# One query copy a tile earlier, a value product over two tiles, output blocks placed anew and partly read by ScalarE

## What was changed

1. A group's first half: output blocks in tiles 2 and 3 are read by ScalarE into `o_scaled` and added by GpSimd, in place of one VectorE instruction. The one in tile 2 of unit 3 goes to `PROJ`, no longer to the bank of keys and values, and the query quarter there goes ahead of it.
2. Second half: blocks in tiles 0 to 3 are 1, 1, 2, 2 (before 2, 0, 2, 2). In tile 3 the `PROJ` block comes ahead of the `CTX` block.
3. The value product of second-half units: its left side was two parts in tile 0, and is one part in tile 0 and one in tile 1 (not for the last two units).
4. ScalarE's copy of a query's first quarter stands in its iteration of tile 0, not of tile 1, where the quarter is issued early.

```diff
 def block_slots(g, u, t):
 
-    if g + 1 < NKV and u < HPG:
-        return {2: [("KV", "DVE")], 3: [("CTX", "DVE")]}.get(t, [])
     if u < HPG:
-        return {2: [("PROJ", "DVE")], 3: [("CTX", "DVE")]}.get(t, [])
+        spare = "KV" if g + 1 < NKV and u + 1 < HPG else "PROJ"
+        return {2: [(spare, "ACT")], 3: [("CTX", "ACT")]}.get(t, [])
     if g + 1 == NKV and u == UNITS - 1:
-        return {1: [("PROJ", "DVE")], 3: [("CTX", "DVE"), ("PROJ", "DVE")]}.get(t, [])
-    if t == 1:
-        return [("PROJ", "DVE"), ("PROJ", "DVE")] if g + 1 == NKV and u == UNITS - 3 else []
-    return [("CTX" if t == 3 else "PROJ", "DVE"), ("PROJ", "DVE")]
+        return {1: [("PROJ", "DVE")], 3: [("PROJ", "DVE"), ("CTX", "DVE")]}.get(t, [])
+    if t == 3:
+        return [("PROJ", "DVE"), ("CTX", "DVE")]
+    more = t == 2 or (g + 1 == NKV and u == UNITS - 3)
+    return [("PROJ", "DVE")] * (2 if more else 1)
@@ pv_parts
-            return {first: [(0, 0, half - 1), (0, half - 1, 2 * half - 2)], 2: [(1, 0, half), (1, half, 2 * half)]}.get(t, [])
+            left, right = [(0, 0, half - 1), (0, half - 1, 2 * half - 2)], [(1, 0, half), (1, half, 2 * half)]
+            if half == TPB and unit + 2 < NU:
+                return {0: left[:1], 1: left[1:], 2: right}.get(t, [])
+            return {first: left, 2: right}.get(t, [])
@@ ScalarE, iteration n
-                if t == 1 and unit + AHEAD_Q < NU:
+                if t == 1 and unit + AHEAD_Q < NU and not early_query(n - 1):
                     q_first_part(unit + AHEAD_Q, PROJ)
...
                 if t == 0 and unit + 1 < NU:
                     q_hi(unit + 1)
+                if t == 0 and unit + AHEAD_Q < NU and early_query(n):
+                    q_first_part(unit + AHEAD_Q, PROJ)
@@ TensorE, iteration n
+                between = len(parts) > 1 and len(blocks) > 1
                 for k, (side, j0, j1) in enumerate(parts):
-                    if k and len(blocks) > 1:
+                    if k and between:
                         out_block_at(n, blocks[0][0], blocks[0][1])
...
-                for k, bank, _ in blocks[1 if parts and len(blocks) > 1 else 0:]:
+                for k, bank, _ in blocks[1 if between else 0:]:
                     out_block_at(n, k, bank)
```

## The program it belongs to

```python
def _dequant_matmul(x, qw, scales):
    w = (qw.astype(jnp.float32) - ZERO) * jnp.repeat(scales, GS, axis=0)
    return x @ w
...
h = _layernorm(x, axis=-1) * (1 + ca) + sa
q, k, v = ...            # _dequant_matmul, then rope on q and k
scores = jnp.einsum('bhqd,bhkd->bhqk', q, k) / math.sqrt(HD)
attn = softmax(where(causal, scores, min))
ctx = jnp.einsum('bhqk,bhkd->bhqd', attn, v)
x = x + ga * _dequant_matmul(ctx, qw_o, scales_o)
h = _layernorm(x, axis=-1) * (1 + cb) + sb
x = x + gb * (silu(h @ W_gate.T) * (h @ W_up.T)) @ W_down.T
```

## Where the time went without the edit

| what | value |
|---|---|
| median of three runs | 1330.39 us |
| profiled execution's own time | 1327.86 us |
| its span | 1326.0 us |
| mean granted clock of TensorE | 0.967 |
| busy TensorE / VectorE / ScalarE / GpSimd | 1152.6 / 995.4 / 607.7 / 624.7 us |
| share of the span | 87% / 75% / 46% / 47% |
| ScalarE's copy of a query's first quarter, 128x512 from PSUM | 679 to 699 ns |

### Profiler output for the unedited kernel

One profiled execution on the slowest core, in us unless ns is written; L12 is line 12 of the kernel. 1 busy time (PEld: TensorE's weight loads), 2 busy tenths in 40 slices (PEclk: granted clock), 3 DMA queues, 4 the chain that ended last, 5 costly groups with the idle time before them and its releaser, 6 DMA issues. The chain is left out here.

```text
span 1326.0 us, 19659 instructions
## 1 busy us (share of the span) xinstructions
PE 1152.6 (87%) x6624; PEld 951.0 (72%) x6624; DVE 995.4 (75%) x1676; ACT 607.7 (46%) x1324; POOL 624.7 (47%) x476
## 2 busy tenths in 40 slices
PE   3688999799979997999799979998988698699997
PEld 2467777677767776777677767776776577578786
DVE  6878779777977797779777977797789778654444
ACT  2356456445644564456445644564445355324121
POOL 2667447544755475537553755365445433411100
PEclk9789999999999999999999999999999799899999
DMA  5222112211221122112111221122123110122222
GB/s 199 64 73 89 49 41 73 64 48 41 73 64 49 40 71 64 51 40 71 60 54 40 69 61 56 41 58 61 51 88 112 48 54 11 56 72 71 72 72 87
DMA packets 46270, 84.80 MB, mean 64 GB/s; under 512 B 7308, under 2 KB 7564, under 8 KB 46172
## 3 DMA queue, kind: packets, MB, share of 16 engines
q1 hardware_dynamic: 46172, 83.55, 20.9%
HBM read 60.33 MB, written 2.23 MB: 47 GB/s over the span
## 5 line engine op out<-in xcount | busy, mean ns | idle before, releaser
L769 ACT CAST pT_hi<-ps 128x512 fp32r<-128x512 f32 (+3 forms) x384 | 172.1, 483 | 346.8 <-PE ps L1275 346.2
L892 DVE SCALAR_TENSOR_TENSOR acc<-ps,s_cols,acc 128x512 f32<-128x512 f32 x250 | 183.9, 747 | 120.2 <-PE ps L1349 120.2
L774 ACT ACTIVATE probs<-ps,neg_max 128x256 f32<-128x256 f32 (+7 forms) x256 | 192.3, 751 | 98.6 <-DVE neg_max L950 97.0
L945 DVE TENSOR_TENSOR pT_lo<-ps,pT_hi 128x512 fp32r<-128x512 f32 (+3 forms) x384 | 200.9, 551 | 31.3 <-ACT pT_hi L769 26.6
L950 DVE TENSOR_REDUCE neg_max<-ps 128x1 f32<-128x256 f32 (+7 forms) x256 | 190.2, 743 | 21.9 <-PE ps L1266 21.7
L1314 PE MATMUL ps<-pT_hi,v_hi 128*128 128x256 f32 x640 | 193.2, 302 | 3.0 <-DVE acc L892 1.8
L1316 PE MATMUL ps<-pT_hi,v_lo 128*128 128x256 f32 x640 | 182.0, 284 | 0.0
L1315 PE MATMUL ps<-pT_lo,v_hi 128*128 128x256 f32 x640 | 181.8, 284 | 0.0
L1275 PE MATMUL ps<-ident,probs 128*128 128x128 f32 x1152 | 169.7, 275 | 1.1 <-DVE pT_lo L945 1.0
L1238 PE MATMUL ps<-hT_hi,wq 128*128 128x512 f32 x256 | 122.6, 479 | 48.9 <-DVE acc L892 19.2
L1348 PE MATMUL ps<-ctx_hi,wo 128*128 128x512 f32 x256 | 115.8, 453 | 54.3 <-ACT q_raw L742 40.9
(11 more groups left out here) (193 smaller groups left out, 2390.4 us busy)
## 6 DMA issues: line engine op xcount, KB each, us to landing
w_int<-in_wjobs SPq DMA_DIRECT2D x80, 256.0 KB, 2.5
gates<-q_raw SPq DMA_DIRECT2D x128, 128.0 KB, 2.3
z<-r_scratch SPq DMA_DIRECT2D x63, 256.0 KB, 3.4
raw<-in_ffn SPq DMA_DIRECT2D x28, 384.0 KB, 2.9
k_sined<-k_raw SPq DMA_DIRECT2D x32, 128.0 KB, 2.3
pT_hi_place<-in_x SPq DMA_DIRECT2D x3, 1024.0 KB, 10.1
out<-acc SPq DMA_DIRECT2D x8, 256.0 KB, 3.3
ctx_hi_place<-in_wmod SPq DMA_DIRECT2D x1, 1024.0 KB, 5.4
```

The source lines that it names most:

```text
L769: act.copy(turned_parts(n, j0, nj)[0], chunk_view(n, c, nj)).then_inc(turn_hi, 1)
L774: act.activation(probs_view(n), scores_view(n), ACT.Exp, bias=neg_max[:, n % 2:n % 2 + 1], scale=-1.0, accum_out=row_sum[:, unit % 2, t:t ...
L892: dve.scalar_tensor_tensor(out=out_sums(k), in0=bank, scalar=out_scale(k), in1=out_sums(k), op0=ALU.mult, op1=ALU.add).then_inc(block_summ ...
L945: dve.tensor_tensor(lo, chunk_view(n, c, nj), f32(hi), ALU.subtract).then_inc(turn_lo, 1)
```

## Measured

Faster: a run takes 3.7% less time than it did.

| | before | after |
|---|---|---|
| median | 1330.01 us (4 runs, 1326.76 to 1331.08) | 1279.76 us (4 runs, 1278.51 to 1282.77) |
| span of the profiled execution | 1326.0 us | 1276.7 us |
| mean granted clock of TensorE | 0.967 | 0.971 |
| busy TensorE / VectorE / ScalarE / GpSimd | 1152.6 / 995.4 / 607.7 / 624.7 us | 1144.1 / 974.9 / 633.5 / 715.7 us |

The ratio is 0.9629, with a 95% interval of 0.9604 to 0.9654: the kernel became 50 us faster.

The account below looks back on a forecast made before the run. TensorE was taken to bound the attention, with about 13.6 us idle a group to win. Terms of -35, -9, -8 and +20 us sum to -32: 1330 becomes 1298 us, 8 times in 10 between 1276 and 1322.

Parts of the forecast that it names:

- The query's copy: Output block in tile 0 of second-half units: its 40.9 us wait for ScalarE's copy falls to about 6, -35 us.
- Unit 3's bank: Unit 3's output block leaves the bank that unit 4's scores need: about -9 of 10.1 us.
- New waits for PROJ: Second half: quarters of tiles 1 and 2 newly wait about 0.6 us for VectorE's block sums, +20 us net.
- Relief of VectorE in the first half: First half: eight sums, 6.0 us a group, leave VectorE for ScalarE and GpSimd; -1 us a group, -8 us.
- The strongest way to slower: Units 1 and 2: GpSimd delivers rotated keys and queries late, 64 us of waits, about 1362 us; chance of slower 0.10.

## Afterwards

### Why the prediction was right in its direction and its range, and wrong in three of its four terms

The prediction was 1298 us, 32 us less than before; 1279.8 us were measured, 50 us less, inside the range of 1276 to 1322, 4 us above its lower end. That it lies inside is in part luck: one term was set 16 us too small, and two others were wrong by 31 and 30 us in opposite directions. It added four terms. (A group, one of eight, has units 0 to 3 as its first half and 4 to 7 as its second; a unit has four tiles, each with one iteration in every engine's program order. `PROJ` is the PSUM bank that query quarters and output blocks share.)

**The query's copy: forecast -35 us, measured -51 us.** This is the main cause of the result: with the copy moved alone the kernel took 1277.3 us against 1328.6, and with it put back alone 1315.4 instead of 1279.8. TensorE issued an output block into a bank that ScalarE had not yet emptied, because the copy stood in ScalarE's order behind two casts and the next tile's exponential; the copy began 2.4 us after its quarter was there. The mechanism was right and the term too small. It counted only the idle time of the wait (40.9 us, of which it kept 6), and TensorE's idle time did fall by 35 us with the copy moved alone: all of the wait went, but about 5 us came back as longer waits of output blocks for VectorE. The other 16 us are TensorE's busy time for the same matmuls (1152.6 before, 1136.5 after), which the forecast put at nothing. A stop makes the matmuls behind it slower: 0.26 us of busy time in a unit at full clock (18.48 and 18.22 us). And the clock fell: before, unit 4 of six of the eight groups ran for a part at half clock (mean 0.92) after an idle stretch of 2.1 us, with one of 1.7 us some 5 us ahead of it; in the last group the mean was 0.85 after a stretch of 3.5 us. With the copy moved the clock stayed at 1.00 in these units. In one kernel in which this unit's work was the same with and without the fall, it took 19.06 and 17.82 us, so a fall cost 1.24 us.

**Unit 3's bank: forecast -9 us, which fits.** The scores' wait of 10.1 us is gone, and with VectorE still reading, unit 3 fell by 1.3 us in six groups, from 12.1 to 10.8 in most, about 8 us in all. This was not run alone, so the 8 us are an estimate from that unit's time.

**New waits for PROJ: forecast +20 us, where the placement gave about -11 us.** The step that failed said that every quarter that newly follows a block costs the 0.6 us that such a wait cost before. It took the average of waits at one place for the price at another, and allowed only some 14 us (two new waits of 0.6 us in 28 units, less 20) for the old waits that the new order ends. The waits of quarters for blocks fell from 24.3 us to 11.2. New waits did come, but they are those of output blocks for query quarters, 18.5 us in 30. With VectorE reading the first-half blocks again, these were 13.8 us, while the quarters' waits for VectorE's sums fell from 43.4 us (with the copy moved alone) to 24.0 and those of blocks for blocks from 14.3 to 4.3. With everything but the ScalarE reading the kernel took 1258.2 us, 19 less than with the copy alone; some 8 of these are unit 3's, which leaves the 11. What makes the placement pay is the split of the value product, which the forecast gave no term: it stands in tile 1 between the query quarter and the block that must wait for VectorE to read it. With the product put together again the kernel took 1297.8 us instead of 1279.8, and the waits of blocks for query quarters were 37.6 us instead of 18.5. Units 5 and 6 of a group were as long as without the placement, 19.4 instead of 18.8 us.

**Relief of VectorE in the first half: forecast -8 us, measured +22 us.** With VectorE reading these blocks again the kernel took 1258.2 us instead of 1279.8; with the first half alone changed in the kernel before, 1330.8 against 1328.6, although unit 3's bank should have given 8 to 10 us there. So the loss is 22 us beside the rest of the change and about 10 to 12 without it. The step that failed is "near full, but the queries and contexts that it makes are wanted a unit or more later": it priced GpSimd's ten microseconds a group of additions at nothing because they have time. That they are late was not seen to cost; what they run beside was. Its additions pushed its work on the keys in time under VectorE's multiplication of the keys, and that one then took 1.77 us instead of 0.68; the minimum of the next tile's scores stood behind it. With GpSimd's additions cut to one column, and ScalarE's copies kept, the multiplication took 0.68 us again, as before the change, and the kernel 1257.3 us. The strongest way to slower that the prediction named was near this one: the right engine and the right units, but a third of the size, and by contention rather than late queries.

The rows from which it worked were windows of 60 and 80 us that it took for a group's two halves. By marks in the trace a group takes 133.1 us, 51.4 and 81.7, so that 15 of the 60 us belong to a second half. TensorE is idle 3.3 us in a first half and 10.4 in a second, and not 5.9 and 7.7; the sum of 13.7 us is the same, and VectorE is as full as it said (45.5 of 51.4 us), so that none of the four terms hangs on it.

The Trainium skill, page "SBUF — State Buffer", section "Who interferes with whom", says that a VectorE instruction with two inputs in SBUF contends with a GpSimd instruction that reads SBUF, and that whichever comes second is fully blocked until the other is done; one with a single SBUF input, outside VectorE's two-port modes, is not. This case agrees: the multiplications of queries and keys (two SBUF inputs) take 0.68 us alone and up to 1.86 us under GpSimd's work, while VectorE's sums, which have one input in PSUM, kept 741 and 746 ns on average. The trace before the change showed it already: the multiplication of the queries (median 682 ns) took up to 1775 ns there. By that rule the forecast would have priced the additions as VectorE time too, not as free.

What stays open is how the 22 us divide between these blocked multiplications and what else 1.3 us more of GpSimd's time for each block shifts. Cutting the additions takes both away. It shortened units 0 to 4 of the sixth group by 2.85 us, 1.85 of them in units 1 and 2, in which the blocked multiplications of the keys stand; so what these cost there is at most about two thirds.

### What to carry to other kernels

When a producer engine waits for a shared bank, look at where its reader stands in its own program order: moving one 0.7 us copy ahead of an iteration's main work gave 51 us, while moving whole sums off the fullest helper engine cost 22. Such a wait can be worth more than its idle time: here 16 of the 51 us were busy time. Price work that goes to GpSimd by what it will run beside: here VectorE's multiplications with two SBUF inputs took turns with it, at 1.77 us instead of 0.68. And put independent work between a bank's write and the next write of the same bank; here the placement without it won nothing in the second half.

### What the runs showed of the hardware that was not expected

Idle stretches of about 2 us on TensorE can cost more than themselves. Around the start of unit 4 two of them, 1.7 and 2.1 us long with some 5 us of work between them, came with a fall to half clock in each of six groups, at 1.24 us a time. With the 2.1 us stretch gone and the 1.7 us one left, the clock did not fall. One stretch of 1.8 us was enough at times: with the first half alone changed it brought the fall in four of the same six groups. In the kernel after, where one wait of 1.8 us is left in that unit, the clock fell in one of the six (the fifth group) and not in the others; that unit took 18.12 us there and 16.72 in the sixth group.

```profile
611.36:629.48 18.12, 15.72 (x83) 12.51 (x83) 14.04 (x20) 9.23 (x21) 15.03 (x11) 0.91 0.28 74
738.21:754.93 16.72, 14.38 (x83) 11.48 (x83) 13.92 (x20) 9.23 (x20) 15.03 (x11) 1.00 0.27 80
```

The same program with the same waits can thus differ by 1.4 us in one unit, as the fall comes or not. What decides it, no run here shows.
